# Mamba block with a mixture of experts: from all pairs computed to chosen pairs only

## The chip, the cores and the metric

The kernel runs on one core of one Trainium2 chip. The metric is the time of one execution on the device, in microseconds; the kernel before takes 2161.28 us, the median of three runs (2159.05 to 2165.87). A core has five engines, each with a queue that it works through in order: TensorE (PE in the rows; PEld is its weight load), VectorE (DVE), ScalarE (ACT), GpSimd (POOL) and SyncE (SP), which here only issues DMAs.

## The reference, cut to what matters

4 sequences of 1024 tokens with 256 features, all in float32. The output is x plus a Mamba layer of the normalised x plus a mixture-of-experts layer of the same normalised x.

```python
xn = layernorm(x)
# Mamba: 512 inner channels, 16 states, causal convolution of 4 taps
x_in, z = split(xn @ in_proj_w.T);  x_in = silu(conv(x_in) + conv_b)
delta = softplus((x_in @ Wx_dt.T) @ dt_proj_w.T + dt_proj_b)
B, C = x_in @ Wx_B.T, x_in @ Wx_C.T                       # 16 numbers per token each
for every token t, state s, channel d:
    h[d,s] = exp(delta[t,d] * A[d,s]) * h[d,s] + delta[t,d] * B[t,s] * x_in[t,d]
    y[t,d] = sum_s C[t,s] * h[d,s] + D[d] * x_in[t,d]
mamba = (y * silu(z)) @ out_proj_w.T
# experts: 32, width 128; each token has the 8 best, weights w (sigmoid, normalised)
shared = (silu(xn @ Wg_s + bg_s) * (xn @ Wu_s + bu_s)) @ Wd_s + bd_s
routed = sum over e of w[t,e] * ((silu(xn @ Wg[e] + bg[e]) * (xn @ Wu[e] + bu[e])) @ Wd[e] + bd[e])
return x + mamba + shared + routed
```

w[t,e] is zero for the 24 experts that a token has not chosen.

## The kernel before

The tokens are worked in 8 chunks of 512 (two halves of each sequence), and each chunk in 16 steps, one per state. In a step, four blocks of 128 channels are scanned over the 512 tokens with channels on the partitions: ScalarE makes the decay exp(delta*A) in PSUM (`decay`, L758), VectorE multiplies delta*x by the row of B that TensorE has spread over the partitions (`inputs`, L1137), scans (L1118), and multiplies the states by the spread row of C (L1160); GpSimd adds that to y (`add_y`, L561).

Beside the scan each step computes two of the 32 experts for all 512 tokens of the chunk, so that the 16 steps go through all of them; a token's weight for an expert that it has not chosen is zero. Expert matmuls are made of three float32r passes over a high and a low part (`in_parts`, L1191): gate and up (L1328, L1332), down (L1345). The hidden values take the tanh, the shift and the high part on ScalarE (L766 to L781), products on GpSimd (L567, L573) and VectorE (L1124, L1131), and TensorE spreads the token weights over the partitions (L1337). Split expert weights are kept in DRAM in the first chunk and loaded again in each later one.

Everything else of a chunk is side work at fixed places of the steps (`FILLS`, L235): the output projection and store of the chunk before ("post"), z and the shared expert of this one ("own"), and layernorm, turning of x, convolution, B and C, delta and router of the next ("pre"). All of these go through one PSUM bank, `p_side`: TensorE fills it, ScalarE or VectorE reads it, and two semaphores count fills and readings. The order of each engine's work is written out by hand in its `steps` function, with the places "start", "A", "early", "down", "B" and "late" at which side work stands.

Of the kernel before, what the change touches and what calls it, by code (L numbers as in the profile page):

```python
# [6 lines left out]
F32R = mybir.dt.float32r  # L7
ALU = mybir.AluOpType
# [16 lines left out]
EN = NE // NS  # L25
TOPK = 8
NI = 128
PARTS = 2
ROWS = 8
LN_EPS, SUM_EPS = 1e-5, 1e-9  # L30
BELOW_ALL = -3.3e38


def build_program(nc, io):
    with ExitStack() as ctx:
# [6 lines left out]
        def sem(name):  # L42
# [3 lines left out]
        in_w = sb("in_w", [P, PARTS, KM, 2 * DI], F32R)  # L46
        dt_fused = sb("dt_fused", [P, G, DI])
        bc_wT = sb("bc_wT", [P, G, 2 * NS])
        out_wT = sb("out_wT", [P, G, DM])
        shared_gu = sb("shared_gu", [P, PARTS, 4 * NI], F32R)  # L50
        shared_dn = sb("shared_dn", [P, 2 * NI])
# [3 lines left out]
        down_b = sb("down_b", [2 * NE, DM])  # L55
        shared_down_b = sb("shared_down_b", [P, KM])
# [5 lines left out]
        gate_b = sb("gate_b", [P, NE + 1])  # L62
        half_gate_b = sb("half_gate_b", [P, NE + 1])
        up_b = sb("up_b", [P, NE + 1])
        ident = sb("ident", [P, P])
        pick = sb("pick", [ROWS, ROWS // 2, P], F32R)
        minus_half = sb("minus_half", [P, TT])
        no_past = sb("no_past", [P, G, PAD])


        x_ln = sb("x_ln", [P, TT, DM])
        x_res = sb("x_res", [P, TT, DM])
        stats = sb("stats", [P, TT, 6])
        mean_var = sb("mean_var", [P, TT, 2])
        var_eps = sb("var_eps", [P, TT])
        rstd = sb("rstd", [P, TT])
        xnT = [sb(f"xnT{i}", [P, PARTS, KM, T], F32R) for i in range(2)]
# [3 lines left out]
        chosen = sb("chosen", [P, TT, NE])  # L81
# [5 lines left out]
        weight_split = sb("weight_split", [P, TT, 2, NE], F32R)  # L87
        weight_rows = x_res[0:2 * NE, TT // 2:TT, :].rearrange("p a d -> p (a d)")
        x_pad = [sb(f"x_pad{i}", [P, PAD + T]) for i in range(2)]
        bc_hi, bc_lo = (tile[0:2 * NS, 0:T].bitcast(F32R) for tile in x_pad)  # L90
        past = sb("past", [P, G, PAD])
        z_tanh = sb("z_tanh", [P, T])
        shared_sig = z_tanh
        z_gate = sb("z_gate", [P, G, T])
        scratch = sb("scratch", [P, G, T])
        conv = [scratch[:, i, :] for i in range(2)]
        conv_tanh = [scratch[:, 2 + i, :] for i in range(2)]
        sp_ln = scratch
        xs2 = sb("xs2", [P, G, T])
        sp_e = sb("sp_e", [P, G, T])  # L100
        delta = [sb(f"delta{i}", [P, G, T]) for i in range(2)]
        du2 = sb("du2", [P, G, T])

        shared_up = x_res[:, 0:TT // 2, :].rearrange("p a d -> p (a d)")
        o_area = sb("o_area", [P, G, T])
        o_sb = o_area[:, 0:KM, :]
        o_tok = o_area[:, KM:G, :].rearrange("p a (b d) -> p (a b) d", d=DM)
        sp_back = o_area


        w_gu = [sb(f"w_gu{i}", [P, PARTS, EN, 4 * NI], F32R) for i in range(2)]
        w_dn = [sb(f"w_dn{i}", [P, PARTS, EN, DM], F32R) for i in range(2)]
        rows = [sb(f"rows{i}", [ROWS, T], F32R) for i in range(2)]
        row_b0 = sb("row_b0", [2, T], F32R)
        h = sb("h", [P, G, T])
        u_in = h
        h_last = sb("h_last", [P, NS, G])
        hc = sb("hc", [P, G, T])
        y = sb("y", [P, G, T])

        act_tile = [sb(f"act_tile{i}", [P, T]) for i in range(EN)]
        gate_in = [sb(f"gate_in{i}", [P, T]) for i in range(EN)]
        hid_hi = [sb(f"hid_hi{i}", [P, T], F32R) for i in range(EN)]
        hid_lo = [sb(f"hid_lo{i}", [P, T], F32R) for i in range(EN)]

        pick_raw = y[0:ROWS, :, 0:P]
        a_exp = h[:, 0, 0:NS * G]
        a_log = h[:, 2, 0:NS * G]
        skip_d = h[:, 1, 0:G]
        x_w, dt_wT = sp_e, hc  # L130
        in_w_raw = scratch[:, :, :].rearrange("p (k a) t -> p k (a t)", k=KM)
        shared_gu_raw = xs2[:, 0, :]


        p_gate = bank("p_gate")
        p_up = bank("p_up")
        p_out = [bank(f"p_out{i}") for i in range(KM)]
        p_bc = bank("p_bc")
        p_w = bank("p_w")
        p_decay = bank("p_decay")  # L140
        p_side = bank("p_side")

        fused_banks = [p_gate, p_up, p_w, p_decay]


        row_store = [nc.dram_tensor(f"row_store{i}", [NS, ROWS, T], F32).ap() for i in range(HALVES)]

        gu_store = nc.dram_tensor("gu_store", [NS, P, PARTS, EN, 4 * NI], F32).ap()
        dn_store = nc.dram_tensor("dn_store", [NS, P, PARTS, EN, DM], F32).ap()


        s_setup = sem("s_setup")
        s_ident = sem("s_ident")
        s_factors = sem("s_factors")
        s_apart = sem("s_apart")
        s_fused = sem("s_fused")
        s_fused_kept = sem("s_fused_kept")
        s_a_exp = sem("s_a_exp")
        s_const_dve = sem("s_const_dve")
        s_const_pool = sem("s_const_pool")  # L160
        s_raw_gu = [sem(f"s_raw_gu{i}") for i in range(2)]
        s_raw_dn = [sem(f"s_raw_dn{i}") for i in range(2)]
        s_raw_copied = sem("s_raw_copied")
        s_gu_hi = sem("s_gu_hi")
        s_gu_lo = sem("s_gu_lo")
        s_dn_hi = sem("s_dn_hi")
        s_dn_lo = sem("s_dn_lo")
        s_gu_kept = [sem(f"s_gu_kept{i}") for i in range(2)]
        s_dn_kept = [sem(f"s_dn_kept{i}") for i in range(2)]
        s_x_ln = sem("s_x_ln")  # L170
# [24 lines left out]
        s_decay = sem("s_decay")
        s_tanh = sem("s_tanh")
        s_sig = sem("s_sig")
        s_gate_in = sem("s_gate_in")
        s_u_in = sem("s_u_in")
        s_scan = sem("s_scan")  # L200
        s_hc = sem("s_hc")
# [26 lines left out]
                   s_u_in, s_scan, s_hc, s_h_last, s_silu, s_act_up, s_hidden, s_hid_hi, s_hid_lo, s_y]  # L228

# [1223 lines left out]
```

## Time and profile before

The profiled execution has a span of 2155.8 us from its first to its last instruction and 25252 instructions; the profile states no time around the span, and the median of the runs is 2161.28 us.

| engine | busy us | share of the span | instructions |
|---|---|---|---|
| TensorE, matmuls | 1892.4 | 88% | 6625 |
| VectorE | 1925.6 | 89% | 2003 |
| ScalarE | 1225.5 | 57% | 2138 |
| GpSimd | 1484.3 | 69% | 911 |

DMAs move 250.03 MB at a mean of 116 GB/s. A busy share is an average over stages, and matmuls overlap in TensorE, so that 88% busy is not 88% of its peak. What a change is worth is read from the stage that it touches, and from who waits for whom there.

### The profile page before, as it was taken

How to read it: one execution, taken by the hardware profiler on the slowest of the kernel's cores; microseconds unless marked ns; L12 is line 12 of the kernel's file. 1: busy time of each engine (PE TensorE's matmuls, PEld its weight loads, DVE VectorE, ACT ScalarE, POOL GpSimd, SP SyncE). 2: the span in 40 equal slices, each digit the busy share in tenths (PEclk: the TensorE clock that was granted, in tenths of full speed). 3: DMA queues.
4: the chain of work that ended last, by engine and by line, in shares of the span. 5: the costliest groups of instructions: out<-in, count | busy, mean ns of one | idle time of the engine just before them, and what ended most of it. 6: DMA issues, size and time to landing. Idle time of an engine off the chain costs nothing.

```text
span 2155.8 us, 25252 instructions
## 1 busy us (share of the span) xinstructions
PE 1892.4 (88%) x6625; PEld 1236.8 (57%) x6625; DVE 1925.6 (89%) x2003; ACT 1225.5 (57%) x2138; POOL 1484.3 (69%) x911
## 2 busy tenths in 40 slices
PE   6688897989979899798988989899897989979987
PEld 3356554666546655565655665556555666646654
DVE  3599999999899998899989999899989999899995
ACT  2566566555655556456555555556566555655663
POOL 0498798666766668666686667766677666876774
PEclk9898999989989899899998999999998989989998
DMA  9333333223223222223232223223222223223331
GB/s 292 120 153 140 141 157 140 101 107 121 97 98 125 99 103 110 100 99 117 104 121 100 99 99 122 93 101 125 102 107 103 99 99 129 91 101 119 128 124 54
DMA packets 65768, 250.03 MB, mean 116 GB/s; under 512 B 8666, under 2 KB 21946, under 8 KB 48842
## 3 DMA queue, kind: packets, MB, share of 16 engines
q1 hardware_dynamic: 65610, 248.25, 31.5%
q8 instruction: 60, 0.98, 0.2%
q14 instruction: 98, 0.80, 0.1%
HBM read 216.76 MB, written 44.04 MB: 121 GB/s over the span
## 4 chain that ended last, share of the span: by engine, by line
PE 35%; DVE 30%; issue 17%; POOL 8%; ACT 6%; DVEq 1%; POOLq 0%; ACTq 0%
DVE h L1118 9%; PE p_up L1193 8%; PE p_out L1345 7%; PE p_gate L1193 7%; DVE h L1137 6%; DVE act_tile L1124 4%; DVE hc L1160 4%; PE p_side L1193 4%; POOL act_tile L567 3%; PE p_side L1284 3%; DVE scratch L945 3%; ACT p_decay L758 2%; POOL y L561 2%; PE p_side L1225 2%; POOL hid_lo L573 2%
## 5 line engine op out<-in xcount | busy, mean ns | idle before, releaser
L1118 DVE TENSOR_TENSOR_SCAN h<-p_decay,h_last,h 128x512 f32<-128x512 f32 x512 | 655.1, 1280 | 55.2 <-ACT p_decay L758 38.9
L561 POOL TENSOR_TENSOR y<-y,hc 128x1024 f32<-128x1024 f32 x256 | 616.4, 2408 | 112.1 <-DVE hc L1160 78.0
L758 ACT ACTIVATE p_decay<-delta,a_neg 128x512 f32<-128x512 f32 x512 | 352.0, 687 | 431.5 <-DVE h L1118 426.5
L567 POOL TENSOR_TENSOR act_tile<-act_tile,gate_in 128x512 f32<-128x512 f32 x256 | 338.7, 1323 | 351.5 <-ACT act_tile L773 351.5
L1193 PE MATMUL p_up<-xnT,w_gu 128*128 128x512 f32 x1536 | 467.8, 444 | 61.1 <-DVE act_tile L1124 60.7
L1193 PE MATMUL p_gate<-xnT,w_gu 128*128 128x512 f32 x1536 | 431.3, 418 | 12.1 <-ACT gate_in L768 11.2
L1193 PEld LDWEIGHTS p_up<-xnT,w_gu 128*128 128x128 f32 x1536 | 300.2, 207 | 193.5 <-DVE act_tile L1124 109.8
L573 POOL TENSOR_TENSOR hid_lo<-act_tile,hid_hi 128x512 fp32r<-128x512 f32 x256 | 353.0, 1379 | 77.1 <-ACT hid_hi L781 77.0
L1345 PE MATMUL p_out<-hid_hi,w_dn 128*128 128x512 f32 x1024 | 381.1, 414 | 0.2 <-POOL hid_lo L573 0.2
L1193 PEld LDWEIGHTS p_gate<-xnT,w_gu 128*128 128x128 f32 x1536 | 289.4, 196 | 119.1 <-issue 31.3
L1137 DVE TENSOR_TENSOR h<-du,p_bc 128x1024 f32<-128x1024 f32 x256 | 307.6, 1202 | 9.3 <-issue 5.7
L1160 DVE TENSOR_TENSOR hc<-h,p_bc 128x2048 f32<-128x2048 f32 x128 | 292.2, 2283 | 8.3
L1345 PEld LDWEIGHTS p_out<-hid_hi,w_dn 128*128 128x128 f32 x1024 | 207.2, 202 | 57.5 <-issue 6.6
L766 ACT ACTIVATE act_tile<-p_gate,half_gate_b 128x512 f32<-128x512 f32 x256 | 173.2, 676 | 99.2 <-PE p_gate L1193 50.7
L1345 PE MATMUL p_out<-hid_lo,w_dn 128*128 128x512 f32 x512 | 210.3, 411 | 0.0
L1124 DVE SCALAR_TENSOR_TENSOR act_tile<-p_up,up_b,act_tile 128x512 f32<-128x512 f32 x256 | 188.0, 734 | 6.3 <-POOL act_tile L567 6.3
L781 ACT ACTIVATE hid_hi<-act_tile 128x512 fp32r<-128x512 f32 x256 | 159.2, 622 | 58.0 <-DVE act_tile L1131 56.7
L1131 DVE SCALAR_TENSOR_TENSOR act_tile<-act_tile,p_w 128x512 f32<-128x512 f32 x256 | 172.7, 675 | 17.5 <-PE p_w L1337 3.9
L768 ACT ACTIVATE gate_in<-p_gate,gate_b 128x512 f32<-128x512 f32 x256 | 173.7, 678 | 0.0
L773 ACT ACTIVATE act_tile<-act_tile 128x512 f32<-128x512 f32 x256 | 159.2, 622 | 0.0
L1337 PE MATMUL p_w<-rows,pick 8*128 8x512 f32 x256 | 128.5, 502 | 16.4 <-DVE act_tile L1131 15.9
L945 DVE SCALAR_TENSOR_TENSOR scratch<-x_pad,conv_w,scratch 128x512 f32<-128x512 f32 x96 | 112.6, 1173 | 33.8 <-ACT scratch L651 16.6
(128 smaller groups left out, 1854.8 us busy)
## 6 DMA issues: line engine op xcount, KB each, us to landing
w_gu<-gu_store SPq DMA_DIRECT2D x112, 1024.0 KB, 5.4
w_dn<-dn_store SPq DMA_DIRECT2D x112, 512.0 KB, 3.3
gu_store<-w_gu SPq DMA_DIRECT2D x16, 1024.0 KB, 3.9
gu_store<-in_w_gu SPq DMA_DIRECT2D x4, 2048.0 KB, 21.7
w_gu<-gu_store SPq DMA_DIRECT2D x16, 512.0 KB, 4.0
dn_store<-w_dn SPq DMA_DIRECT2D x16, 512.0 KB, 4.7
x_ln<-in_x SPq DMA_DIRECT2D x9, 512.0 KB, 4.7
dn_store<-in_w_dn SPq DMA_DIRECT2D x4, 1024.0 KB, 24.7
```

The source lines that it names most:

```text
L561: pool.tensor_tensor(y[:, blocks, :], y[:, blocks, :], hc[:, blocks, :], ALU.add)\
L567: pool.tensor_tensor(act_tile[j][:, :], act_tile[j][:, :], gate_in[j][:, :], ALU.mult)\
L573: pool.tensor_tensor(hid_lo[j][:, :], act_tile[j][:, :], hid_hi[j][:, :].bitcast(F32), ALU.subtract).then_inc(s_hid_lo, 1)
L758: act.activation(p_decay[:, :], delta[ch.half][:, g, :], ACT.Exp, scale=a_neg[:, s * G + g:s * G + g + 1]).then_inc(s_decay, 1)
L768: act.activation(gate_in[j][:, :], p_gate[:, :], ACT.Identity, bias=gate_b[:, s * EN + j:s * EN + j + 1]).then_inc(s_gate_in, 1)
L945: dve.scalar_tensor_tensor(out=conv[g % 2], in0=tile[:, tap:tap + T], scalar=conv_w[:, g, tap:tap + 1], in1=conv[g % 2], op0=ALU.mult, op1 ...
L1118: dve.tensor_tensor_scan(h[:, g, :], p_decay[:, :], u_in[:, g, :], h_last[:, s, g:g + 1], ALU.mult, ALU.add).then_inc(s_scan, 1)
L1124: dve.scalar_tensor_tensor(out=act_tile[j][:, :], in0=p_up[:, :], scalar=up_b[:, s * EN + j:s * EN + j + 1], in1=act_tile[j][:, :], op0=AL ...
L1137: dve.tensor_tensor(u_in[:, blocks, :], du2[:, blocks, :], all_blocks(p_bc, 2), ALU.mult)\
L1160: dve.tensor_tensor(hc[:, :, :], h[:, :, :], all_blocks(p_bc), ALU.mult).then_inc(s_hc, 1)
L1193: mm = pe.matmul(out[:, :], w, x, start=(start and at == 0), stop=(stop and at == len(passes) - 1))
L1345: mm = pe.matmul(p_out[m][:, :], w_dn[k][:, part, j, m * P:(m + 1) * P], hid[:, :], start=False, stop=(last and part == 1))
```

## The change

The expert layer computes only the pairs of a token and an expert that the router has chosen. All 8 chunks are normalised and routed ahead of the first step, while chunk 0's side work is done between (`MEANWHILE`). Each token's row (256 features, 32 weights, a one and its number) is kept in DRAM. A function `route` on VectorE counts pairs by expert, gives every expert whole tiles of 128 slots, and works out each pair's slot and each tile's expert; 288 tiles hold the 32768 pairs and the rest of each expert's last tile. GpSimd then copies each row into its 8 slots in DRAM by indirect DMA: 256 of them, each with 128 rows, and 32 more for spare slots, eight per step in steps 0 to 35.

From step 38 to step 121, 144 pairs of tiles are computed, one or two in a step; the last pair's down product follows in step 122. For each pair SP loads the 256 token rows, reads the tile's expert number into a register, loads that expert's weights (384 KB a tile) into a ring of six, and loads the tile's column of token weights and its token numbers. TensorE turns the token rows, adds the expert's bias by a matmul with a table, multiplies gate and up and then down in plain float32; ScalarE scales the result by the token weights, and GpSimd adds the rows to the output by indirect DMAs that add, even tiles into the output and odd ones into a sum of their own, which is added at the end.

In the scan, B and C no longer are spread. The scan's input is made with tokens on the partitions: ScalarE scales a tile of delta*x by a column of B (`make_uT`), and TensorE turns the four tiles of a step into PSUM (`turn_u`), where the scan reads them, in all chunks. The states are turned on TensorE as well (`turn_h`), and VectorE multiplies them by a column of C and adds them to y in one operation (`add_y`). GpSimd keeps no elementwise work but the convolution's gate, softplus and the last states (`keep_h`). All projections are plain float32 with one part. The steps are written out without a hardware loop.

The core of the diff; new functions that repeat old ones under other names are left out:

```diff
-CHUNKS = BATCH * HALVES
-PARTS = 2
-ROWS = 8
+TILES = 288
+PAIRS = TILES // 2
...
+SPREAD_PER_STEP = 8
+FIRST_MOE = 38
...
+W_RING = 6
+X_RING = 4
+COL_RING = 8
+LAST_MOE = 122
+U_SLOTS = 6
...
+def pairs_in(n):
+
+    span = LAST_MOE - FIRST_MOE
+    at = min(max(n - FIRST_MOE, 0), span)
+    upto = min(max(n + 1 - FIRST_MOE, 0), span)
+    return list(range(at * PAIRS // span, upto * PAIRS // span))
...
+            def load_pair(q):
...
+                sp.dma_start(xt[q % X_RING], slots[:, :, 0:DM]).then_inc(S_xt[q % X_RING], 16)
+                k = q % COL_RING
+                for j in range(2):
+                    tile = 2 * q + j
+                    expert = sp.value_load(tile_expert[0:1, tile:tile + 1], min_val=0, max_val=NE - 1)
+                    w = tile % W_RING
+                    if tile >= W_RING:
+                        sp.wait_ge(S["down"], (tile - W_RING) // 2 + 1)
+                    sp.dma_start(w_tile[w], io["expert_w"][bass.ds(expert, 1), :, :].rearrange("o p c -> p (o c)"))\
+                      .then_inc(S_w[w], 16)
...
+            def spread(at):
...
+                pool.indirect_dma_start(
+                    slot_store[:, :], bass.IndirectOffsetOnAxis(ap=slot_of[:, at:at + 1], axis=0),
+                    rows[j % 2][:, t, :], None).then_inc(S_spread[j % 2], 16)
...
+            def add_tile(tile):
...
+                wait(pool, S_added[j], 16 * adds_before[tile])
...
+                pool.indirect_dma_start(
+                    (io["out"], odd_sum)[j][:, :],
+                    bass.IndirectOffsetOnAxis(ap=token_of[:, k, j:j + 1].bitcast(U32), axis=0),
+                    y_rows[q % 2][:, j, :], None, compute_op=ALU.add).then_inc(S_added[j], 16)
...
+            def make_uT(n, t):
...
+                if m >= U_SLOTS:
+                    act.wait_ge(S["u"], G * ((m - U_SLOTS) // TT + 1))
+                act.activation(u_area[:, m % U_SLOTS, :], du[:, t, :], ACT.Copy, scale=bcT[c % 2][:, t, s:s + 1])\
+                   .then_inc(S["uT"], 1)
...
+            def gate(q):
+                act.wait_ge(S["gu"], q + 1)
+                wait(act, S["gated"], q - 1)
+                act.activation(gate_tanh[q % 2], p_gu[:, 0:2 * NI], ACT.Tanh, scale=0.5).then_inc(S["gate_tanh"], 1)
...
+                tile = y[c % 2][:, t, :]
+                dve.scalar_tensor_tensor(out=tile, in0=p_h[t % 2][:, :], scalar=bcT[c % 2][:, t, NS + s:NS + s + 1],
+                                         in1=tile, op0=ALU.mult, op1=ALU.add).then_inc(S["y"], 1)
+
+            def gated_up(q):
+                dve.wait_ge(S["gate_tanh"], q + 1)
...
+                dve.tensor_tensor(hid[q % 2], gated, p_gu[:, 2 * NI:4 * NI], ALU.mult).then_inc(S["hid"], 1)
...
+            for n in range(ALL_STEPS):
+                c, s = divmod(n, NS)
+                scan(n, 0)
+                if n >= 1:
+                    add_y(n - 1, 0)
+                scan(n, 1)
+                if n >= 1:
+                    add_y(n - 1, 1)
+                if gu_pair(n - 1, 1) is not None:
+                    gated_up(gu_pair(n - 1, 1))
+                beside(table, c, s, 1)
+                scan(n, 2)
+                if n >= 1:
+                    add_y(n - 1, 2)
+                if gu_pair(n, 0) is not None:
+                    gated_up(gu_pair(n, 0))
+                beside(table, c, s, 2)
+                scan(n, 3)
+                if n >= 1:
+                    add_y(n - 1, 3)
+                beside(table, c, s, 3)
...
+            def turn_h(n, t):
+                pe.wait_ge(S["scan"], G * (n + 1))
+                wait(pe, S["y"], TT * n + t - 1)
+                for g in range(G):
+                    mm = pe.transpose(p_h[t % 2][:, g * P:(g + 1) * P], h[n % 2][:, g, t * P:(t + 1) * P], ident[:, :])
...
+            def turn_u(n, g):
+                m = G * n + g
+                pe.wait_ge(S["uT"], TT * (n + 1))
+                wait(pe, S["scan"], m - 1)
...
+            def gate_up(q, j):
+                if j == 0:
+                    pe.wait_ge(S["xgT"], q + 1)
+                    wait(pe, S["hid"], q)
...
+            def down(q):
+                pe.wait_ge(S["hid"], q + 1)
+                wait(pe, S["y_rows"], 2 * q)
...
```

The order of a step on VectorE stands in the diff. With `first` and `second` for a step's pairs and `late` for the second pair of the step before, the other two engines' steps are:

- TensorE: `turn_h(n-1, 0)`, `turn_h(n-1, 1)`, `turn_u(n, 2)`, place 1, `gate_up(first, 0)`, `turn_h(n-1, 2)`, `gate_up(first, 1)`, `turn_u(n, 3)`, `turn_h(n-1, 3)`, `turn_tokens(first+1)`, `down(first-1)`, place 2, `turn_u(n+1, 0)`, `gate_up(second, 0)`, place 3, `turn_u(n+1, 1)`, `gate_up(second, 1)`, `turn_tokens(second+1)`, `down(first)`.
- ScalarE: `make_uT(n+1, 0)`, `gate(late)`, `make_decay(n, 2)`, `take_xg(late+1)`, `make_uT(n+1, 1)`, place 1, `make_decay(n, 3)`, `take_down`, `make_uT(n+1, 2)`, place 2, `make_uT(n+1, 3)`, `gate(first)`, `take_xg(first+1)`, `make_decay(n+1, 0)` and `(n+1, 1)`, `take_down`, place 3.

Side work now has the places 1, 2 and 3 (4 to 6 in a chunk's last step): a product of TensorE, its reading by ScalarE and what VectorE does with it stand at the place of the same number on each of the engines.

## Rows read from the trace of the kernel before

**Rows 1.** The page, busy us (share of the span) xinstructions.
```profile
PE 1892.4 (88%) x6625; PEld 1236.8 (57%) x6625; DVE 1925.6 (89%) x2003; ACT 1225.5 (57%) x2138; POOL 1484.3 (69%) x911
```

**Rows 2.** Windows: busy us (instructions) by engine, granted clock, DMA share, GB/s.
```profile
core 0: us, PE busy (x) PEld busy (x) DVE busy (x) ACT busy (x) POOL busy (x), PEclk, DMA share, GB/s
883.00:1143.00 260.00, 233.82 (x831) 154.17 (x831) 241.67 (x253) 152.50 (x268) 178.84 (x109) 0.94 0.29 106
2135.00:2156.00 21.00, 11.29 (x24) 4.68 (x24) 5.26 (x8) 0.20 (x1) 1.70 (x1) 0.77 0.07 26
```

**Rows 3.** The page, chain that ended last, share of the span by engine.
```profile
PE 35%; DVE 30%; issue 17%; POOL 8%; ACT 6%; DVEq 1%; POOLq 0%; ACTq 0%
```

**Rows 4.** VectorE by line: shape, count, busy us, mean ns, idle before.
```profile
L1118 DVE TENSOR_TENSOR_SCAN h<-p_decay,h_last,h 128x512 f32<-128x512 f32 x512 | 655.1, 1280 | 55.2 <-ACT p_decay L758 38.9
...
L1137 DVE TENSOR_TENSOR h<-du,p_bc 128x1024 f32<-128x1024 f32 x256 | 307.6, 1202 | 9.3 <-issue 5.7
L1160 DVE TENSOR_TENSOR hc<-h,p_bc 128x2048 f32<-128x2048 f32 x128 | 292.2, 2283 | 8.3
...
L1131 DVE SCALAR_TENSOR_TENSOR act_tile<-act_tile,p_w 128x512 f32<-128x512 f32 x256 | 172.7, 675 | 17.5 <-PE p_w L1337 3.9
...
L945 DVE SCALAR_TENSOR_TENSOR scratch<-x_pad,conv_w,scratch 128x512 f32<-128x512 f32 x96 | 112.6, 1173 | 33.8 <-ACT scratch L651 16.6
```

**Rows 5.** GpSimd by line, the same columns.
```profile
L561 POOL TENSOR_TENSOR y<-y,hc 128x1024 f32<-128x1024 f32 x256 | 616.4, 2408 | 112.1 <-DVE hc L1160 78.0
L567 POOL TENSOR_TENSOR act_tile<-act_tile,gate_in 128x512 f32<-128x512 f32 x256 | 338.7, 1323 | 351.5 <-ACT act_tile L773 351.5
```

**Rows 6.** Timeline of TensorE's matmuls: start us, us, line, names, shapes, count.
```profile
930.36 0.60 PE L1234 MATMUL p_side<-ident,x_ln 128*128 128x128 f32 x4
930.89 0.49 PE L1337 MATMUL p_w<-rows,pick 8*128 8x512 f32 x1
...
934.94 0.66 PE L1234 MATMUL p_side<-ident,x_ln 128*128 128x128 f32 x4
935.36 1.65 PE L1193 MATMUL p_gate<-xnT,w_gu 128*128 128x512 f32 x6
...
957.98 1.08 PE L1269 MATMUL p_side<-router_w,xnT 128*128 128x32 f32 x8
...
959.32 1.08 PE L1269 MATMUL p_side<-router_w,xnT 128*128 128x32 f32 x8
...
1050.01 3.70 PE L1284 MATMUL p_side<-xs,dt_fused 128*128 128x512 f32 x8
```

**Rows 7.** Timeline of ScalarE and of a scan that waits for it.
```profile
1007.67 0.67 ACT L766 ACTIVATE act_tile<-p_gate,half_gate_b 128x512 f32<-128x512 f32 x1
...
1008.24 0.67 ACT L768 ACTIVATE gate_in<-p_gate,gate_b 128x512 f32<-128x512 f32 x1
...
1017.43 0.69 ACT L758 ACTIVATE p_decay<-delta,a_neg 128x512 f32<-128x512 f32 x1 [0.44 <-DVE h L1118]
...
1018.16 1.28 DVE L1118 TENSOR_TENSOR_SCAN h<-p_decay,h_last,h 128x512 f32<-128x512 f32 x1 [0.18 <-ACT p_decay L758]
```

**Rows 8.** SP's issue in the timeline; DMA issues: count, KB, us to landing.
```profile
1004.37 0.32 SPq L332 DMA_DIRECT2D w_gu<-gu_store  x1
...
w_gu<-gu_store SPq DMA_DIRECT2D x112, 1024.0 KB, 5.4
w_dn<-dn_store SPq DMA_DIRECT2D x112, 512.0 KB, 3.3
```

**Rows 9.** VectorE by line: first and last of 15 kinds of routing and layernorm instructions.
```profile
L890 DVE TENSOR_SCALAR x_ln<-x_ln,mean_var,rstd 128x256 f32<-128x256 f32 x32 | 20.3, 695 | 1.6 <-POOL rstd L510 1.6
...
L995 DVE RECIPROCAL aff_inv<-aff_sum 128x4 f32<-128x4 f32 x8 | 1.4, 178 | 0.3
```

**Rows 10.** Timeline of VectorE: the first scan and the last.
```profile
94.45 1.28 DVE L1118 TENSOR_TENSOR_SCAN h<-p_decay,h_last,h 128x512 f32<-128x512 f32 x1
...
2124.80 1.28 DVE L1118 TENSOR_TENSOR_SCAN h<-p_decay,h_last,h 128x512 f32<-128x512 f32 x1 [0.18 <-ACT p_decay L758]
```

More of the change, by code:

```diff
@@ new lines, in beside, with alone @@
+        def beside(table, c, s, place_no):
+            for kind, work in table.get((s, place_no), ()):
+                if kind in kinds_of(c):
+                    work(c + SHIFT.get(kind, 1))
+        def alone(table, c, first, behind):
+            for s, place_no in sorted(table):
+                if first <= s < behind:
+                    beside(table, c, s, place_no)
+        ROUNDS = CHUNKS + 3
+        MEANWHILE = {4: (6, 7), 5: (7, 8), 6: (8, 10), 7: (10, 11), 8: (11, 12), 9: (12, 13), 10: (13, 15)}
@@ new lines, in find_experts @@
+            def find_experts():
+                pe.wait_ge(S["bounds"], 6)
+                pe.wait_ge(S["logits"], CHUNKS)
+                for i in range(2):
+                    mm = pe.transpose(p_gu[0:2 * NE, i * P:(i + 1) * P], bounds[:, i, :], ident[:, :])
+                mm.then_inc(S["bound_t"], 1)
+                pe.wait_ge(S["expert_of"], 1)
+                pe.matmul(p_x[0:1, 0:TILES], expert_no, expert_of[:, :].bitcast(F32), start=True, stop=True)                  .then_inc(S["eid"], 1)
@@ L1305, in _ @@
-            table = {at: [(kind, fill(name, products[name]))] for at, (kind, name) in FILLS.items()}
-            table[(3, "A")] += [("once", fuse), ("once", constants)]
-            table[(9, "A")].append(("once", fused))
-            table[(0, "down")] = [("own", biases)]
-            table[(SHARED_DOWN_STEP, "A")] = [("own", shared_down)]
-            def sides(ch):
-                alone(table)(ch)
-                if ch is start:
-                    pe.wait_ge(s_row_b0, ONE + 16)
-                    pe.matmul(p_bc[:, :], pick[0:2, 0, :], row_b0[:, :], start=True, stop=True).then_inc(s_b, 1)
@@ L1400, in _, with turn_du, work @@
-            all_chunks(pe, sides, steps)
+                    if part == 1:
+                        mm.then_inc(S["filled"], 1)
+                return work
+            def turn_du(t):
+                def work(tgt):
+                    begin(f"duT{t}", tgt)
+                    pe.wait_ge(S["du"], 2 * (tgt + 1))
+                    for g in range(G):
+                        mm = pe.transpose(p_side[:, g * P:(g + 1) * P], du_turned[:, g, t * P:(t + 1) * P], ident[:, :])
+                    mm.then_inc(S["filled"], 1)
+                return work
@@ L1403 @@
+            for t in range(TT):
+                turn_h(ALL_STEPS - 1, t)
+            for s, place_no in sorted(table):
+                beside(table, CHUNKS, s, place_no)
 def kernel(**inputs):
```

2205 lines of the change are left out of this document (1183 added, 1022 removed), and 13 rows, old and new, of tables (FILLS, SIDE).

## The prediction

> **What bounds the kernel now.** I read the busy shares first: VectorE 89% and TensorE 88% of the span [rows 1]. Then the stretches: one chunk of 16 steps takes 260 us, 16.2 us a step, in which VectorE is busy 241.7 us and TensorE 233.8 us, at a granted clock of 0.94; GpSimd is busy 178.8 us and ScalarE 152.5 [rows 2]. So two engines are nearly full in every chunk, and the chain of waits agrees: 35% of it is TensorE, 30% VectorE, 17% issue, 8% GpSimd [rows 3]. A saving on one of the two alone would be worth little. Loading is no limit: DMA share 0.29 in a chunk [rows 2].
>
> **What goes.** The dense expert work: per step 36 matmuls of 512 columns for two experts, the spreading of B, C and expert weights over partitions on TensorE, VectorE's u and hc products (307.6 and 292.2 us in all, 1.20 and 2.28 us each) and nearly all of GpSimd's elementwise work, led by the y additions (616.4 us) [rows 4, 5].
>
> **What comes, by engine.** Per step there are four scans (1.28 us each, [rows 4]) and four new updates of y, each a VectorE operation on one PSUM and one SBUF tile of 128x512; the nearest row is L1131 with 0.675 us [rows 4]. That is 7.8 us. Chunk side work on VectorE (convolution 12 x 1.17 by L945, gates, softplus) comes to about 28 us a chunk, 1.75 a step: 9.6 us where 15.1 stood.
>
> TensorE turns h and u: 32 transposes of 128x128 per step in eight groups of four. Such a group, from its start to that of the group behind it, takes 0.53 or 0.42 us [rows 6]; 0.47, so 3.8 us a step. A pair of expert tiles needs 4 transposes, 2 bias matmuls of 256 columns, 8 float32 matmuls with 128 columns each and 2 with 256. A float32 matmul is two instructions: 0.125 us each where only 32 columns move (eight and a bias of two from one start to the next in 1.34 us) and 0.46 us where 512 do (eight in 3.70 us) [rows 6]. For 128 columns the rows give 0.115 (a quarter of 0.46) to 0.24 (both added up); I take 0.125, as the row of 32 columns shows that loading the weights alone costs that. A tile's gate and up is then 1.0 us (bounds 0.9 and 1.9), the bias 0.2, the down product of a pair 0.9, the whole pair 3.8. Side work is 40 float32 matmuls of 512 columns a chunk (0.92 each), 24 of 256 (0.46), 16 of 128 (0.25) and 13 groups of transposes (0.47): 58 us, 3.6 a step.
>
> 144 pairs stand in 84 steps: 60 steps hold two pairs, 24 one. TensorE's own sum there is 3.8 + 3.6 + 1.71 x 3.8 = 13.9 us a step, VectorE's 9.6 + 1.71 x 0.8 = 11.0, ScalarE's about 10 (four u tiles and four decays at 0.57 to 0.69, three short readings a pair, the side work). No engine would fill 16 us. What decides is the loop of handoffs, because p_gu and the p_h and p_u banks are few and each engine takes its work in order.
>
> **The loop with two pairs.** TensorE turns h block 0 (0.6, first start to last end); VectorE updates y, scans, updates y, and makes the late pair's hidden values (0.68 + 1.28 + 0.68 + 0.8; 256 columns at 0.4 each), which frees p_gu; TensorE then does gate/up of the next tile, a turn of h, the second tile, and the fourth turn of u (1.2 + 0.5 + 1.0 + 0.6); ScalarE makes the last two u tiles and the tanh (starts 0.57 apart, [rows 7], so 1.2 + 0.4); VectorE multiplies (0.8); TensorE does the second pair's tiles, a turn of u, tokens and a down product (1.2 + 0.5 + 1.0 + 0.5 + 0.9), and the loop is round. That is 13.7, and six handoffs at 0.04 us (a decay ends at 1018.12, its scan starts at 1018.16, [rows 7]) make 14.0 us. With one pair the loop runs over the third and fourth scan: 0.6 + 1.6 + 0.8 + 2 x 1.28 + 0.7 + 0.5 + 1.2 + 0.5 + 1.0 = 9.4, with handoffs 9.6. 60 x 14.0 + 24 x 9.6 = 1070 us.
>
> Side work lengthens this loop. TensorE has 2.8 us free before it may write p_gu, which hides place 1. In place 2 ScalarE reads TensorE's side product between two u tiles, so product, reading and VectorE's part stand one behind the other. In step 7 that is 1.8 (x's matmuls), 1.8 (four readings) and 3.5 (three taps at L945's mean): 7 us, the most; the least is 0.7, the 16 steps together 51. Place 3 adds 17 of TensorE, and the turning of du at a chunk's end 6. Of 74 a chunk I take 60, as some falls into steps with one pair: 3.8 us x 84 = 319. Bounds: 1.5 and 4.6 a step. Expert stage: 1389 us, 16.5 a step.
>
> **Steps without tiles.** There VectorE's 9.6 us bounds, with the chunk change 10.5; seven such steps end the loop: 74 us. In the first 36 GpSimd sends 288 indirect DMAs of 128 rows, eight a step, and its own 1.1 us of side work a step (12 passes over 128x512 a chunk) stands in the same queue. The trace of before has no GpSimd DMA. The low end is SP's issue of a plain one, 0.32 us, the high end GpSimd's longest pass, 2.41 us [rows 5, 8]; I take 1.3, near its pass over 128x512 (1.32, [rows 5]), since each row's target has to be read and written by software. Then 8 x 1.3 + 1.1 = 11.5 us exceeds VectorE's 10.5: 36 x 11.5 = 414 us. The ends give 378 and 731.
>
> In the expert stage GpSimd's two adding DMAs a pair (2.6 us) and SP's per pair (six issues at 0.32 us, two register loads of unknown price between that and a small store's landing) lie beside the loop. SP may load a pair's weights once the pair three earlier has been used; 2 x 384 KB land in about 5 us (512 KB in 3.3, 1024 KB in 5.4, [rows 8]), and the loop leaves them 9 us. If that cover is gone, TensorE waits for w.
>
> **Start and end.** Before, scanning starts at 94 us [rows 10]. Now all eight chunks are routed first: 15 kinds of VectorE instruction, from L890 (20.3 us over eight chunks) down to L995 (1.4), together 81 us [rows 9], and some 70 waits for a result of its own at about 0.1: 88 us; waiting for x and the constants 15, chunk 0's convolution and softplus 21, the slot table 18 (six passes over 1024 columns at 1.2 by L1137 and 32 maxima at 0.18, the rest small), the first inputs 8: 150 us. From the last scan's end to the end stand 30 us now [rows 10]; the turns of y come to it and the turns of the output go, and I take 33.
>
> **Sum.** 150 + 414 + 74 + 1389 + 33 = 2060 us of span against 2155.8. The median of the runs is 5.5 us above that span, so 2065 us against 2161: 4% less. A gain of 0.3% (6.5 us) is about what a measurement can tell from no change.
>
> **A rule against the change.** The rows show a clock of two levels, 2.4 and 1.2 GHz: mean 0.94 where TensorE is busy 234 of 260 us, 0.77 in the tail with 11 of 21 [rows 2]. The Trainium skill (TensorE: Matmul & The Clock Gate, "Part 4: PE-mode transpose") says that the full clock does not engage for transposes. Before, transposes are single groups between matmuls, so no row tests it. If it holds, the steps without tiles run at half clock; that is the third case below.
>
> **Rivals.** (1) The forecast, chance 0.46; its own range is 1960 to 2160.
>
> (2) The handoffs hide better than I read, and TensorE's sum bounds the expert stage: 84 x 13.9 = 1168 in place of 1389, so 1850 us. For it: before, the two fullest engines reach 93% and 90% in a chunk; against: five engines pass work round in each step. Chance 0.17.
>
> (3) The clock. TensorE is no longer nearly full: 7.5 of 10.5 us without tiles, half of it transposes. At 1.2 GHz its 7.5 become 15, so 43 steps x 4.5 = 194 us more; in the expert stage the 8 us of TensorE in the loop double, and with a quarter of that stage at half clock that is 168 more: about 2420 us. For it: the clock of 0.77 where it idles half the time. Against: in the expert stage float32 matmuls come in every gap. It ends slower than before from about 100 us of such cost, which half clock in every second step without tiles would already bring. Chance 0.17.
>
> (4) GpSimd's queue: if an indirect DMA costs 2.41 us there, 36 steps take 20.4 us and the run 2380 us; from 1.7 us a DMA (14.7 a step, 115 us more) it is slower than before. GpSimd's rows for 1024 columns (2.4 us) speak for it, SP's issue against. Chance 0.15. The Trainium skill (DMA: Bandwidth & Descriptors, "SWDGE vs HWDGE vs iDMA") says that GpSimd writes its descriptors into SBUF and that VectorE's two-port mode locks it out of there, which no row here shows.
>
> (5) The tiles don't come in time: TensorE waits 3 us a pair for weights or token rows, 144 x 3 = 430, so 2500 us. The 9 us of lead speak against it. Chance 0.05.
>
> **Chances and range.** Faster by over 0.3%: nearly all of (1), all of (2) and a little of (3) and (4) with small prices, 0.62; within 0.3%: 0.04; slower: 0.34. The range 1800 to 2400 leaves out the far ends of (3) to (5) and a better (2).
>
> **What would show it.** The first scan near 150 us; steps 0 to 35 at 11.5 us with GpSimd nearly full; steps of 14 to 20 us with tiles, TensorE idle before the bias matmul until VectorE's hidden product, VectorE idle before the y update until TensorE's turn of h; a mean clock above 0.85. Wrong it would be if GpSimd's indirect DMAs cost under 1 us or over 1.7, if the clock is near 0.5 while h and u alone are turned, if a gate/up tile takes 1.9 us, or if w or token rows release TensorE.

## The result, and the profile after

The changed kernel takes 2264.73 us (2263.37 to 2267.87), the kernel before on the same chip 2160.16: a ratio of 1.048 (1.046 to 1.050). It is 4.8% slower; I had forecast 4% faster. The profiled execution spans 2264.1 us, and its page shows no full engine, where before two stood at 88% and 89% [rows 1]:

```profile
PE 1732.6 (77%) x9804; PEld 1342.3 (59%) x9804; DVE 1320.3 (58%) x1894; ACT 1170.7 (52%) x2106; POOL 919.5 (41%) x790
...
PEclk8577896987898979999899988899898988979998
```

The groups of the page (busy us, mean ns of one, idle time before them and what ended it):

```profile
L576 POOL DMA_INDIRECT out_y<-y_rows,token_of x144 | 238.3, 1655 | 914.4 <-ACT y_rows L846 866.1
L1466 PE MATMUL p_u<-ident,u_area 128*128 128x128 f32 x2048 | 351.1, 300 | 295.8 <-ACT u_area L817 230.0
L1205 DVE SCALAR_TENSOR_TENSOR y<-p_h,bcT,y 128x512 f32<-128x512 f32 x512 | 375.9, 734 | 289.9 <-PE p_h L1457 289.4
L817 ACT ACTIVATE u_area<-du,bcT 128x512 f32<-128x512 f32 x512 | 360.3, 714 | 250.1 <-PE p_u L1466 248.7
L1193 DVE TENSOR_TENSOR_SCAN h<-decay_sb,p_u 128x512 f32<-128x512 f32 x256 | 310.2, 1212 | 54.5 <-ACT decay_sb L827 51.0
L548 POOL DMA_INDIRECT slot_store<-row_ring,slot_of x256 | 253.3, 989 | 75.0 <-issue 74.5
L1211 DVE SCALAR_TENSOR_TENSOR area<-area,p_gu 128x256 f32<-128x256 f32 x144 | 60.1, 417 | 354.2 <-ACT area L833 354.2
L1485 PE MATMUL p_gu<-expert_of,expert_b 64*128 64x256 f32 x288 | 71.4, 330 | 109.2 <-DVE area L1215 108.7
```

The single operations cost about what I took: the y update 0.73 us (0.68), the scan 1.21 to 1.27 (1.28), and a spread 0.99 us busy plus 0.30 of issue, one every 1.27 us (1.3). Idle time stands where the prediction had put it: TensorE's bias matmul waits for VectorE's hidden values (L1215), the y update for the turned states (L1457). The largest wait on VectorE I had not priced apart: 354 us before L1211 for the tanh of ScalarE (L833).

Where the time went, counted from one step's first scan to the next (L1193, four scans a step):

| stretch | predicted | measured |
|---|---|---|
| before the first scan | 150 | 193.8 |
| steps 0 to 35 | 414 (11.5 a step) | 423.6 (11.8) |
| 84 steps with tiles | 1389 (16.5) | 1535 (18.3) |
| seven others | 74 | 67.7 |
| from the last step's first scan | 33 | 43.7 |

Three windows of an expert chunk: a step in which ScalarE has no side work (2), the step with the z products (4) and the last (15); columns as in [rows 2]:

```profile
1162.90:1176.85 13.95, 11.09 (x81) 9.82 (x81) 10.09 (x16) 7.70 (x15) 6.43 (x5) 1.00 0.83 187
1191.58:1216.40 24.82, 22.01 (x132) 16.84 (x133) 10.80 (x16) 11.20 (x21) 7.89 (x6) 1.00 0.58 131
1404.27:1429.75 25.48, 18.21 (x114) 16.36 (x113) 11.25 (x16) 10.98 (x21) 10.78 (x8) 0.83 0.70 155
```

The first runs in 14 us. The long ones are those with side work, and one timeline shows how (step 4, start us and us; ScalarE's order there is third u tile, reading of z, fourth u tile, tanh):

```profile
1204.33 1.06 PE L1493 MATMUL p_gu<-area 128*128 128x128 f32 x8
1205.86 0.73 ACT L817 ACTIVATE u_area<-du,bcT 128x512 f32<-128x512 f32 x1 [2.27 <-PE p_u L1466]
1207.40 1.88 PE L1360 MATMUL p_side<-xnT,in_w 128*128 128x512 f32 x4
1209.32 0.60 ACT L679 ACTIVATE z_tanh<-p_side 128x512 f32<-128x512 f32 x1 [2.73 <-PE p_side L1360]
1209.81 0.71 ACT L817 ACTIVATE u_area<-du,bcT 128x512 f32<-128x512 f32 x1
1210.42 0.37 ACT L833 ACTIVATE area<-p_gu 128x256 f32<-128x256 f32 x1
1210.83 0.42 DVE L1211 SCALAR_TENSOR_TENSOR area<-area,p_gu 128x256 f32<-128x256 f32 x1 [5.54 <-ACT area L833]
1211.85 0.46 PE L1485 MATMUL p_gu<-expert_of,expert_b 64*128 64x256 f32 x2 [0.62 <-DVE area L1215]
```

Gate and up are done at 1205.4, their tanh starts at 1210.4. Between, ScalarE stands in its own order before a reading whose product TensorE only reaches after a turn of h, the tokens and a down product. But TensorE itself is busy for 22.0 of this step's 24.82 us, so the wait is the smaller part of what makes this step long.

### The profile page after: what moved, and what is told of

Read it like the earlier page. It is cut to its first block and busy times, and to the rows that moved or that the text cites. A ratio compares the mean times of both kernels' runs of the same rounds, so it can differ in the third digit from the quotient of the medians.

```text
span 2264.1 us, 31963 instructions
## 1 busy us (share of the span) xinstructions
PE 1732.6 (77%) x9804; PEld 1342.3 (59%) x9804; DVE 1320.3 (58%) x1894; ACT 1170.7 (52%) x2106; POOL 919.5 (41%) x790
## 5 line engine op out<-in xcount | busy, mean ns | idle before, releaser
L1466 PE MATMUL p_u<-ident,u_area 128*128 128x128 f32 x2048 | 351.1, 300 | 295.8 <-ACT u_area L817 230.0
L1205 DVE SCALAR_TENSOR_TENSOR y<-p_h,bcT,y 128x512 f32<-128x512 f32 x512 | 375.9, 734 | 289.9 <-PE p_h L1457 289.4
L1466 PEld LDWEIGHTS p_u<-ident,u_area 128*128 128x128 f32 x2048 | 262.4, 155 | 401.6 <-ACT u_area L817 299.8
L827 ACT ACTIVATE decay_sb<-delta,a_neg 128x512 f32<-128x512 f32 x512 | 364.8, 718 | 242.5 <-DVE h L1193 241.7
L817 ACT ACTIVATE u_area<-du,bcT 128x512 f32<-128x512 f32 x512 | 360.3, 714 | 250.1 <-PE p_u L1466 248.7
L1493 PE MATMUL p_gu<-area 128*128 128x128 f32 x2304 | 363.3, 307 | 0.0
L1193 DVE TENSOR_TENSOR_SCAN h<-decay_sb,h_kept,p_u 128x512 f32<-128x512 f32 x256 | 326.0, 1273 | 49.5 <-ACT decay_sb L827 47.8
L1193 DVE TENSOR_TENSOR_SCAN h<-decay_sb,p_u 128x512 f32<-128x512 f32 x256 | 310.2, 1212 | 54.5 <-ACT decay_sb L827 51.0
L1493 PEld LDWEIGHTS p_gu<-area 128*128 128x128 f32 x2304 | 321.4, 216 | 19.0 <-issue 3.4
L1457 PE MATMUL p_h<-ident,h 128*128 128x128 f32 x2048 | 312.4, 289 | 3.1 <-DVE h L1193 2.3
L1457 PEld LDWEIGHTS p_h<-ident,h 128*128 128x128 f32 x2048 | 259.9, 151 | 27.0 <-issue 13.8
L1211 DVE SCALAR_TENSOR_TENSOR area<-area,p_gu 128x256 f32<-128x256 f32 x144 | 60.1, 417 | 354.2 <-ACT area L833 354.2
## 6 DMA issues: line engine op xcount, KB each, us to landing
odd_sum<-spare_row SPq DMA_DIRECT2D x1, 4224.0 KB, 27.5
```

The source lines that it names most:

```text
L817: act.activation(u_area[:, m % U_SLOTS, :], du[:, t, :], ACT.Copy, scale=bcT[c % 2][:, t, s:s + 1])\
L827: act.activation(target, delta[c % 2][:, g, :], ACT.Exp, scale=a_neg[:, s * G + g:s * G + g + 1])\
L1193: dve.tensor_tensor_scan(h[n % 2][:, g, :], decay, u, initial, ALU.mult, ALU.add).then_inc(S["scan"], 1)
L1205: dve.scalar_tensor_tensor(out=tile, in0=p_h[t % 2][:, :], scalar=bcT[c % 2][:, t, NS + s:NS + s + 1], in1=tile, op0=ALU.mult, op1=ALU.add ...
L1457: mm = pe.transpose(p_h[t % 2][:, g * P:(g + 1) * P], h[n % 2][:, g, t * P:(t + 1) * P], ident[:, :])
L1466: mm = pe.transpose(p_u[g % 2][:, t * P:(t + 1) * P], u_area[:, slot, g * P:(g + 1) * P], ident[:, :])
```

## The experiments

Each ratio is against the kernel before, run on the same chip. Two theories were open: S, side work stands in the loop of handoffs and was sized too small; L, the loop itself is longer than 14 us.

**No side work** (`e1_no_side`).

```diff
         def kinds_of(c):
             kinds = set()
+            if c >= 0:
+                return kinds
 ...
```

> This leaves out the side work of every chunk behind the first (projections, convolution, softplus, gates, turning of du, output): all chunks reuse chunk 0's delta, du, B and C; scans, y updates, turns, spreads, tiles and adds stay. Theory S (the loop of handoffs is as I worked it out, side work in it was taken too small): a step with tiles takes 12 to 13 us in place of 18.3, the 84 steps about 1070, the run 1680 to 1760 us. Rival L (side work costs 3.8 us a step as I took it, the loop itself is longer than 14.0): 14 to 15 us a step, the run 1800 to 1880 us. Under both, steps 0 to 35 fall only from 11.8 to about 10.3 us, since GpSimd's eight spreads at 1.27 us stay.

1766.05 us (0.817), between the ranges of S and L. The steps with tiles take 1155 us, 13.75 a step, so side work cost 380 us of 1535 (4.5 a step), more than my 319 and inside its bounds; their mean granted clock is 0.92, and 0.91 in the changed kernel. The loop is also longer than 1070. Apart from those at a chunk's change, its steps fall into classes: steps after a one-pair step take 9.5 us each (I had 9.6), the others 14.1, about 15.6 or 17.0. Windows of one of the first kind and three of the others:

```profile
993.10:1002.59 9.49, 8.71 (x69) 7.72 (x68) 7.92 (x11) 6.70 (x13) 3.31 (x3) 1.00 0.66 145
1002.59:1016.70 14.11, 10.97 (x87) 10.01 (x86) 8.89 (x13) 8.19 (x17) 6.43 (x5) 1.00 0.86 189
1016.70:1032.23 15.53, 12.62 (x87) 11.66 (x86) 8.89 (x13) 8.18 (x17) 6.42 (x5) 0.89 0.76 163
1032.23:1049.20 16.97, 12.98 (x79) 12.04 (x78) 8.89 (x13) 8.19 (x17) 6.42 (x5) 0.80 0.70 153
```

The work of VectorE and ScalarE is the same in the last three (8.89, 8.19); what differs is the granted clock: 1.00, 0.89, 0.80. TensorE's rows in the last of them show the bias late after an idle time and then a gate/up tile of 2.07 us, where 1.16 is usual:

```profile
1035.62 0.60 PE L1454 MATMUL p_u<-ident,u_area 128*128 128x128 f32 x4
1038.83 0.76 PE L1473 MATMUL p_gu<-expert_of,expert_b 64*128 64x256 f32 x2 [2.61 <-DVE area L1203]
1039.53 2.07 PE L1481 MATMUL p_gu<-area 128*128 128x128 f32 x8
```

So a third theory, K: behind that idle time the clock falls to 1.2 GHz. It does not fall each time: the bias of the 14.11 us step waits for the same 2.61 us, and that step keeps the full clock. Steps 0 to 35 take 350.5 us, 9.7 a step, where I expected 10.3. Steps 5 to 16 of this run take 10.2 us each, eight spreads at 1.27: GpSimd's queue sets them, as predicted. (In chunk 1 the scans don't wait for it and run ahead in 7.3 us; step 33 then stands 53.7.)

**Reading behind the tanh** (`e2_read_late`). This edit and the next two start from the changed kernel, each by itself.

```diff
                     make_uT(n + 1, 2)
-                beside(table, c, s, 2)
 ...
                     make_decay(n + 1, 0)
+                beside(table, c, s, 2)
```

> ScalarE's readings of place 2 move behind the early pair's tanh and the next step's first decay; nothing else moves. Theory S (ScalarE's in-order wait for TensorE's place-2 product holds up the last u tile and the tanh behind it): 1 to 2 us less in eleven of sixteen steps with tiles, 50 to 100 us less in all, about 2190 us. Rival: TensorE then waits for the late reading before its place-3 product, and the time moves there: 2250 to 2300 us.

2086.09 us (0.965; 0.964 to 0.967): 179 us less than the changed kernel, by moving one line in ScalarE's order. The steps with tiles fall from 1535 to 1365 us. At the same place of the same step, the tanh now follows the u tiles, and z is read while TensorE goes on:

```profile
1134.14 1.06 PE L1493 MATMUL p_gu<-area 128*128 128x128 f32 x8
1136.91 0.36 ACT L833 ACTIVATE area<-p_gu 128x256 f32<-128x256 f32 x1
1137.21 1.88 PE L1360 MATMUL p_side<-xnT,in_w 128*128 128x512 f32 x4
1137.30 0.42 DVE L1211 SCALAR_TENSOR_TENSOR area<-area,p_gu 128x256 f32<-128x256 f32 x1 [2.21 <-ACT area L833]
1139.12 0.60 ACT L679 ACTIVATE z_tanh<-p_side 128x512 f32<-128x512 f32 x1 [0.76 <-PE p_side L1360]
```

VectorE's wait for the tanh, summed over one chunk by the view of waits, changed kernel and then this one:

```profile
DVE area L1211 <- ACT area L833: 69.6, 16, 7.6
```
```profile
DVE area L1211 <- ACT area L833: 35.9, 16, 3.4
```

34 us a chunk; the chunk lost 30 (298 to 268). Theory S holds, with more than the 50 to 100 us that I gave it. The step shown, filled by TensorE, only goes from 24.82 to 22.81 us. More is won where TensorE has room, as in step 7, changed kernel and then this one:

```profile
1248.57:1269.61 21.04, 17.29 (x98) 13.14 (x97) 11.05 (x17) 11.73 (x26) 6.41 (x5) 0.92 0.61 138
```
```profile
1170.80:1187.58 16.78, 15.88 (x101) 12.38 (x99) 11.06 (x16) 11.74 (x26) 6.41 (x5) 1.00 0.79 177
```

The granted clock rises with it, here from 0.92 to 1.00 and over the 84 steps from 0.91 to 0.95. So the 170 us hold the shorter wait and the higher clock behind it together; no run parts the two.

**The chunk change one step ahead** (`e3_ahead`; the tables of all engines moved alike).

```diff
-(15, 3): ("duT", "duT0"), ... (15, 6): ("duT", "duT3"),
+(15, 1): ("duT", "duT0"), ... (15, 4): ("duT", "duT3"),
-(11, 2): ("pre", "dt0"), ... (13, 2): ("pre", "dt3"),
+(10, 2): ("pre", "dt0"), ... (12, 2): ("pre", "dt3"),
 ...
```

> The dt products, softplus and the product delta times x move one step ahead (B and C behind them), and du is turned in places 1 to 4 of a chunk's last step in place of its end. Theory C (the chunk change is a serial chain that stops VectorE for about 10 us at each chunk's end, and was taken at 6): steps 14 and 15 fall from 24 and 22 us to 17 and 16 in the expert stage, step 15 from 19 to 12 in the first two chunks: 70 to 90 us less, about 2185 us. Rival (the engines do the same work and are full enough that the order does not matter): less than 25 us.

2232.26 us (1.033): 32 less, between the two. In the changed kernel VectorE stands still for 8 to 10 us at each chunk's end. Du's four turns share one bank and take turns with their readings, and four u tiles follow:

```profile
1424.58 0.66 PE L1428 MATMUL p_side<-ident,scratch 128*128 128x128 f32 x4 [0.69 <-ACT du L784]
1425.28 0.60 ACT L784 ACTIVATE du<-p_side 128x512 f32<-128x512 f32 x1 [0.75 <-PE p_side L1428]
1425.91 2.56 ACT L817 ACTIVATE u_area<-du,bcT 128x512 f32<-128x512 f32 x4
1429.73 1.28 DVE L1193 TENSOR_TENSOR_SCAN h<-decay_sb,h_kept,p_u 128x512 f32<-128x512 f32 x1 [10.38 <-ACT decay_sb L827]
```

Moved ahead, that wait is 7.0 us in the same chunk. Step 13, which now holds softplus's logarithm, becomes long in step 14's place (21 to 26 us), and step 15 stays at 20 to 26 us in the expert stage where theory C had 16: most of the time only moved.

**Eight u tiles** (`e4_slots8`).

```diff
-U_SLOTS = 6
+U_SLOTS = 8
 ...
```

> Eight tiles for the turned inputs of the scan in place of six (the unused third B tile gives the room), so ScalarE's third and fourth u tile need not wait for TensorE's last turn of u of the step. Theory W (that wait, 41.8 us a chunk in the row of u_area, lies on the loop): 1.5 to 2.5 us less a step with tiles, 120 to 200 us less, about 2100 us. Rival (ScalarE has slack there, the tanh behind it waits for gate and up anyway): within 20 us of the changed kernel.

2244.94 us (1.039): 20 less, so the rival. The wait at ScalarE's u tile (250 us in the page's row) was nearly all slack. It is gone, but ScalarE's readings of side products, those of place 2 right behind it among them, now wait 360 us where they waited 214 (both from 640 to 2180 us).

**Idle matmuls without side work** (`e5_no_side_fill` with five, `e9_no_side_fill2` with two).

```diff
                 if first is not None:
+                    if gu_pair(n - 1, 1) is not None:
+                        for _ in range(2):
+                            pe.matmul(p_side[:, :], ident[:, :], xnT[:, 0, :], start=True, stop=True)
                     gate_up(first, 0)
```

> The kernel without side work, and with five idle float32 matmuls of 512 columns (about 0.46 us each) on TensorE ahead of each early pair's bias, where it stands idle for 2.61 us waiting for VectorE's hidden values; their result goes to a bank that nobody reads. Theory K (the loop with two pairs is 14.1 us as worked out, and the 15.5 to 17.0 us steps without side work come from a lower granted clock behind that idle time): the clock stays near 1.0 in the expert stage, all two-pair steps take 14.1 to 14.5, the run about 1680 to 1705 us. Rival (the clock falls for another reason, or the longer steps have another cause): 1765 us, or more by what the idle matmuls add.

> The kernel without side work and with two idle matmuls in place of five: a float32 matmul of 512 columns takes 0.92 us, so five were 4.6 us in a gap of 2.61 us, and two are 1.85. Theory K (the clock alone makes the two-pair steps longer than 14.1 us): the clock stays at 1.0, the two-pair steps take 14.1 to 14.3 us, the 84 steps with tiles some 70 us less than the 1155 without idle matmuls, the run 1690 to 1705 us. Rival (the idle matmuls cost their time, or the clock falls nevertheless): 1760 us or more.

Five gave 1785.08 us: the clock stayed at 1.00 in all sixteen steps of a chunk, but I had sized the filling at half its cost, and those behind two pairs became 15.75 us. Two gave **1688.48 us (0.782)**, 78 us less than without: 118 matmuls whose result nobody reads make the kernel faster. Steps 8, 9 and 10 of the same chunk; 8 and 9 are the 15.53 and 16.97 us above, and their idle time before the bias is now 0.90:

```profile
992.58:1006.69 14.11, 12.70 (x91) 10.66 (x90) 8.90 (x13) 8.19 (x17) 6.41 (x5) 1.00 0.82 181
1006.69:1020.80 14.11, 11.56 (x83) 9.65 (x82) 8.89 (x13) 8.19 (x17) 6.42 (x5) 1.00 0.87 191
1020.80:1030.29 9.49, 8.70 (x68) 7.72 (x67) 7.92 (x11) 6.70 (x13) 3.31 (x3) 1.00 0.67 139
```

But for those at a chunk's change, steps behind two pairs take 14.1 and the others 9.5, and the 84 steps 1075 us against my 1070, at a mean clock of 1.00. Theory K is shown for the kernel without side work; L falls.

**The edits together** (`e6_late_ahead_slots`, and `e7_and_spread_behind`, in which GpSimd spreads behind its other work of a step).

```diff
-                spread_some(n)
                 q = down_pair(n - 1, 1)
 ...
                 beside(table, c, s, 2)
+                spread_some(n)
```

> The late reading of place 2, the chunk change one step ahead and the eight u tiles together. If the three gains stand for themselves: 2086 less 32 less 20, about 2034 us. Theory F (with the late reading the steps with tiles are nearly filled by TensorE, 14.5 of 16.3 us, so the chunk change is all that is left to win): 2040 to 2060, the u tiles' part gone. If ahead and slots gain more once the readings are out of the way: 1990 to 2020.

> The same, and GpSimd sends a step's eight spreads behind its place 2 in place of ahead of its place 1. Theory G (GpSimd's queue is full in steps 0 to 35: 288 spreads at 1.27 us and its side work, 400 us in all): those steps stay at 395 to 425 us in sum, the stalls only move; within 15 us of the kernel without this edit. Rival O (the order: softplus waits behind eight spreads, 17 us twice): 25 to 40 us less.

2042.72 us (0.945) and 2031.18 us (0.941). The first lies in theory F's range, 9 us above the plain sum. With the second, steps 0 to 35 go from 406.7 to 395.2 us: the queue's sum stays and the gain is 11.5 us, as theory G has it. In the changed kernel that queue shows once in each of the first two chunks, where ScalarE's logarithm waits for softplus's rest behind eight spreads and VectorE stands for 12.35 us:

```profile
357.35 0.96 POOL L548 DMA_INDIRECT slot_store<-row_ring,slot_of  x1 [0.30 <-issue]
358.33 1.27 POOL L514 TENSOR_TENSOR sp_back<-scratch,sp_back 128x512 f32<-128x512 f32 x1
359.68 1.28 ACT L777 ACT_TABLE_LOAD   x1 [16.51 <-POOL sp_back L514]
362.91 2.29 DVE L1143 TENSOR_TENSOR delta<-delta,scratch 128x2048 f32<-128x2048 f32 x1 [12.35 <-ACT scratch L777]
```

With the spreads behind, ScalarE's wait there falls from 16.5 and 13.7 us (the two chunks) to 9.6 and 10.4, but VectorE's stays at 12.4 and 12.1.

**Place 1 as well** (`e8_late_both`, on the late reading).

```diff
-                beside(table, c, s, 1)
                 make_decay(n, 3)
+                beside(table, c, s, 1)
```

> The late reading of place 2, and ScalarE's place 1 behind the step's last decay. My price of place 1 was nothing, since TensorE has 2.6 us free there: within 8 us of 2086. Rival (ScalarE's wait for that product holds up the decay and the reading of the down product): 20 to 50 us less.

2079.67 us (0.962), 6 less than the late reading alone: place 1 is hidden, as priced.

**The start** (`e10_start_lag`, on the four edits).

```diff
-                if r in MEANWHILE:
-                    alone(table, -1, *MEANWHILE[r])
+                if r - 1 in MEANWHILE:
+                    alone(table, -1, *MEANWHILE[r - 1])
 ...
```

> The four edits together, and while the chunks are routed VectorE takes chunk 0's convolution and softplus one round behind the other engines. Theory V (the start is 44 us longer than I took because VectorE, in its own order, waits 90 us for ScalarE, TensorE and loads, most of it ahead of chunk 0's operations, while routing stands behind them): the first scan comes 15 to 30 us earlier, about 2010 us. Rival (chunk 0's chain is as long as the routing, and its end comes later instead): 2025 to 2050 us.

2029.99 us (0.941), no difference from 2031.18, so theory V fails; the first scan comes at 194.7 us, later than the 189.3 with the four edits alone. VectorE's waits only changed their releaser: with the four edits alone convolution and softplus wait 34.9 us for ScalarE, here the logits wait 32.0 us for TensorE:

```profile
DVE scratch L1125 <- ACT scratch L726: 18.0, 2, 14.8
DVE sp_back L1135 <- ACT scratch L771: 16.9, 3, 12.0
```
```profile
DVE logits L967 <- PE p_x L1287: 22.1, 3, 10.8
...
DVE logits L967 <- PE p_gu L1287: 9.9, 2, 6.6
```

**Idle matmuls in the full kernel** (`e11_four_fill`; one or two, into the bank of the token rows, once these have been read).

```diff
 ...
+                        if idle:
+                            pe.wait_ge(S["xgT"], first + 1)
+                        for _ in range(idle):
+                            pe.matmul(p_x[:, :], ident[:, :], in_w[:, 0, 0:T], start=True, stop=True)
                     gate_up(first, 0)
```

> The four edits together (2031 us) and one or two idle matmuls (0.92 us each, their result is never read) ahead of an early pair's bias where no long side product stands in place 1. Theory K (idle TensorE ahead of the bias lowers the clock in the full kernel too, 0.88 to 0.93 in steps 0, 1, 9, 10 and 14 of a chunk): the clock of those steps goes to 1.0, 1 to 1.5 us less in five steps of each chunk with tiles, 25 to 40 us less, about 2000 us. Rival (side products fill that gap already, and idle matmuls delay TensorE's work that is on the path there): 2030 to 2060 us.

**1999.18 us (0.924; 0.922 to 0.927)**, 32 less than without, as theory K has it, and 7.6% less than the kernel before: the fastest of those that compute the whole result. The steps with tiles go from 1332 to 1303 us, their mean clock from 0.95 to 0.98. Step 9 of the chunk, without and with:

```profile
1167.75:1181.61 13.86, 11.25 (x76) 10.41 (x75) 11.02 (x16) 9.38 (x19) 9.01 (x7) 0.88 0.72 153
```
```profile
1156.32:1169.02 12.70, 11.61 (x81) 9.46 (x79) 10.88 (x16) 9.83 (x20) 9.04 (x7) 1.00 0.78 164
```

## Why the prediction was wrong

The bottleneck and its mechanism were right in the main: over the expert stage no engine is full (TensorE is busy 1243 of 1535 us), and a loop of handoffs with side work in it sets the step. In single steps TensorE is nearly full, as in step 4, which the sum did not have. The sum was 204 us of span too low (2060 against 2264.1), and 201 of that stand in three terms that were sized too small.

1. **Expert stage, "1389 us, 16.5 a step"**, measured 1535. Two sizes in it were off.
   - "six handoffs at 0.04 us make 14.0 us", "9.4, with handoffs 9.6": as a loop at full clock this is confirmed to 0.1 us (14.1 and 9.5, `e9`); the parts that I listed in fact add up to 13.8, and with handoffs to 14.1. What I left out is that this very loop makes TensorE wait 2.6 us before an early bias, and that the clock often falls behind it. Without side work that is 1155 less 1075, 80 us. I had read that gap as cover only ("2.8 us free before it may write p_gu, which hides place 1"). The third rival had the clock, but put it mainly in the steps without tiles and argued that float32 matmuls "come in every gap" of the expert stage; they do not in this one. What the clock costs in the changed kernel itself was not measured. Its side products fill part of the gaps (25 of over 1.5 us are left, against 59 without side work), yet its steps with tiles ran at 0.91; with the four edits, at 0.95, filling the gaps gave 32 us back.
   - "Of 74 a chunk I take 60": measured 380 us over 84 steps, 72 a chunk. I had named the chain (product, reading, VectorE's part behind one another in place 2) and then assumed that some of it falls into steps with one pair, where it costs less; 72 of my 74 came. The line in ScalarE's order that holds place 2 was worth 170 us in the steps with tiles, the clock's share included. With it moved they still take 290 us more than the bare loop at full clock; TensorE is then busy 1182 of 1365 us, near its own sum of 1168, and no run divides the rest further.
2. **"the first inputs 8: 150 us"**, measured 193.8. I added VectorE's instructions (81, 21 and 18 us) and took little waiting, 15 us of it for x and the constants. VectorE is busy 97 us there and waits for the rest, above all for ScalarE and TensorE, whose order interleaves chunk 0's work with routing. Which chain sets the end is open: the one reordering tried moved the waits and brought the first scan no earlier.
3. **The end, 33 us**, measured 43.7 from the last step's first scan: 37 from the last scan's end, where I meant it to start, and 7 of the last step itself, which my sum left out.

Right were the spread steps (11.5 against 11.8 in the mean, though single steps took 7.1 to 27.5; 1.27 us a DMA against 1.3, so the fourth rival's 1.7 is not reached), the loads (no wait for weights or token rows is among the fifty largest of a chunk) and the accumulating DMAs' place beside the loop, though at 1.56 to 1.66 us they cost more than the 1.3 I took. Steps without tiles are shorter than I had: 7.1 to 7.3 us, where I had 10.5; in the spread stage GpSimd covers that.

The rule weighed against the change, that the full clock does not engage for transposes (the Trainium skill, TensorE: Matmul & The Clock Gate, "Part 4: PE-mode transpose"), can be tested in the run without side work, whose steps before the tiles hold nothing but turns on TensorE. Two windows of it:

```profile
265.00:275.00 10.00, 7.33 (x33) 6.08 (x33) 6.97 (x9) 5.15 (x9) 7.70 (x10) 0.50 0.43 125
410.00:420.00 10.00, 6.28 (x45) 4.82 (x46) 10.00 (x12) 6.91 (x11) 7.56 (x9) 1.00 0.33 119
```

Both levels occur with turns alone: 0.50 where GpSimd holds a step to 10.2 us, 1.00 where VectorE runs it in 7.3. So the rule does not hold here as it stands; with turns alone the level still differs, and in these two stretches so does what the turns wait for.

The sign followed from the sum: my reserve against the kernel before was 96 us, the two sizes of the expert stage alone took 146. The late reading, which is no part of the idea of the change, makes the kernel 179 us faster.

## What to carry to other kernels

In a loop of handoffs, price each engine's own order: an instruction that waits for another engine is a wait for everything listed behind it, and here it was a reading that stood in ScalarE's order ahead of work that others waited for, while TensorE had not yet reached its product; moving that one line took off 179 us. A gap in which TensorE waits is not only cover for other work: look at the granted clock of the steps behind it, step by step, since equal work at 1.00, 0.89 and 0.80 took 14.1, 15.5 and 17.0 us here. Where such a gap can't be filled with useful work, matmuls that nobody reads may pay, but only as many as fit: two of 0.92 us in 2.61 saved 78 us, five cost 19.

## What was not expected of the hardware

GpSimd's indirect DMA of 128 rows of 290 floats occupies it for 0.99 us, with 0.30 between two; one that adds rows of 256 floats takes 1.56 to 1.66. VectorE's pairs of a scan and a y update over 128x512, where nothing else holds them up, start 1.8 us apart, less than the sum of their recorded durations (1.21 + 0.73), so a step without tiles can run in 7.1 us.

Of the 256 spreads of the changed kernel, eleven took 1.13 to 2.39 us, the longest two beside softplus's last operation on VectorE (L1143, 2.29 us) and the others beside its convolution or delta times x. In the run without side work, where VectorE has only scans and y updates beside them, none took over 1.1. What holds them up was not tested.
